# An earlier staged load, redealt weight splits and later GpSimd side jobs in an attention and expert kernel

**Profiler page.** How to read it: one execution, slowest core, us unless ns; L and a number is a source line. 1 busy time by engine, 2 the same in 40 slices (tenths; PEclk the granted TensorE clock), 3 DMA queues, 4 the chain that set the end, 5 groups by cost and what they waited for, 6 DMA issues and landing times.

```text
span 466.1 us, 8603 instructions
## 1 busy us (share of the span) xinstructions
PE 401.6 (86%) x3009; PEld 226.4 (49%) x3009; DVE 313.4 (67%) x635; ACT 228.0 (49%) x408; POOL 211.4 (45%) x251
## 2 busy tenths in 40 slices
PE   3789984889879879878988878999998999999991
PEld 3244532334544446433544345565655666666660
DVE  7678594359888878998887853789844444444441
ACT  2445663577574757736777545345222323232320
POOL 2395952543227934368252862110510646464332
PEclk9999998699999999997999979999999999999997
DMA  8456489268942588945446201995531454434210
GB/s 269 159 131 143 164 237 227 91 184 212 257 112 90 175 190 261 288 133 169 128 137 213 62 1 46 344 358 202 148 123 46 73 96 72 89 65 87 27 20 0
DMA packets 46192, 67.96 MB, mean 146 GB/s; under 512 B 5380, under 2 KB 33668, under 8 KB 46152
## 3 DMA queue, kind: packets, MB, share of 16 engines
q1 hardware_dynamic: 31064, 36.74, 27.8%
q10 hardware_dynamic: 9936, 22.55, 14.8%
q0 software_dynamic: 5152, 8.14, 8.9%
HBM read 43.14 MB, written 25.18 MB: 147 GB/s over the span
## 4 chain that ended last, share of the span: by engine, by line
PE 57%; DVE 16%; ACT 6%; POOL 6%; DMA 5%; issue 5%; SPq 3%; ACTq 1%; DVEq 0%; POOLq 0%
PE bank L1504 35%; PE bank L1660 5%; PE bank L1644 4%; DVE mx L1137 3%; PE bank L1615 3%; DMA stage<-in_down 2%; PE bank L1885 2%; DMA qk_d<-W 2%; ACT W L887 2%; PE bank L1592 1%; SPq L532 1%; DVE x_sb L1182 1%; DVE rowg L1238 1%; POOL W L740 1%; POOL W L759 1%
## 5 line engine op out<-in xcount | busy, mean ns | idle before, releaser
L887 ACT ACTIVATE W<-bank 128x512 f32<-128x512 f32 (+1 forms) x176 | 93.8, 562 | 63.5 <-PE bank L1644 42.4
L1137 DVE TENSOR_REDUCE mx<-bank 128x1 f32<-128x384 f32 (+3 forms) x176 | 105.2, 633 | 26.2 <-PE bank L1617 22.5
L1504 PE MATMUL bank<-W 128*128 128x256 f16 (+2 forms) x756 | 104.7, 291 | 4.5 <-DVE x_sb L1182 1.8
L1504 PEld LDWEIGHTS bank<-W 128*128 128x128 f16 x756 | 73.0, 99 | 37.8 <-issue 8.2
L759 POOL TENSOR_SCALAR_AFFINE_SELECT W<-W 128x512 f32<-128x512 f32 x64 | 48.7, 764 | 86.9 <-ACT W L887 86.8
L1644 PE MATMUL bank<-W 128*128 128x512 f16 (+3 forms) x256 | 64.1, 308 | 20.1 <-ACT W L887 18.8
L1504 PE MATMUL bank<-W,h2T 128*128 x276 | 67.3, 380 | 0.8 <-issue 0.8
L830 POOL DMA_INDIRECT out<-h2T,sidx x23 | 36.3, 1578 | 64.1 <-DVE h2T L1474 63.8
L1615 PE MATMUL bank<-W 126*128 126x128 f16 (+3 forms) x208 | 53.6, 309 | 5.2 <-DVE mx L1137 4.7
L1660 PE MATMUL bank<-W 128*32 128x128 f32 (+3 forms) x512 | 49.6, 462 | 4.5 <-POOL W L759 4.4
L1644 PEld LDWEIGHTS bank<-W 128*128 128x128 f16 x256 | 21.5, 98 | 58.5 <-ACT W L887 36.7
(11 more groups left out here) (173 smaller groups left out, 557.3 us busy)
## 6 DMA issues: line engine op xcount, KB each, us to landing
w_d<-rowg ACTq DMA_DIRECT2D x18, 512.0 KB, 3.8
W<-w_d SPq DMA_DIRECT2D x18, 512.0 KB, 8.0
stage<-in_gup ACTq DMA_DIRECT2D x14, 512.0 KB
qk_d<-W SPq DMA_DIRECT2D x48, 128.0 KB
W<-qk_d SPq DMA_DIRECT2D x32, 192.0 KB, 5.5
stage<-in_down ACTq DMA_DIRECT2D x7, 512.0 KB
x_sb<-in_x SPq DMA_DIRECT2D x4, 512.0 KB, 8.9
h_d<-gbb SPq DMA_DIRECT2D x4, 512.0 KB, 4.6
```

The costliest lines, as they stand in the source:

```text
L887: a.activation(PT[j][:, i:i + m, :], t_bank(N)[:, 0:m * w].rearrange("p (i n) -> p i n", i=m), ACT.Exp).then_inc(s_exp, 1)
L1137: v.tensor_reduce(mx_v[:, b % 2, hp0 // 4, par, i:i + m, t], s_bank(N)[:, 0:m * w].rearrange("p (i n) -> p i n", i=m), AX.X, ALU.max).then ...
L1504: i = t_.matmul(outp, l, r, start=(n == 0), stop=(n == len(prods) - 1), **kw)
```

**Starting point.**

| | before |
|---|---|
| median of 3 runs | 470.62 us (469.96 to 471.55) |
| profiled execution, its own time | 467.88 us |
| span of the profile | 466.1 us |
| TensorE matmuls busy | 401.6 us (86%) |
| VectorE busy | 313.4 us (67%) |
| ScalarE busy | 228.0 us (49%) |
| GpSimd busy | 211.4 us (45%) |
| mean granted TensorE clock | 0.969 of full speed |

**Reference program.**

```python
# x: 4 batches x 512 tokens x 256; 16 heads of 16; 8 experts, hidden 512, top 1
mod = (_silu(c) @ wmod).reshape(4, 6, 1, -1)       # sa, ca, ga, sb, cb, gb
h = _layernorm(x) * (1 + ca) + sa
q, k, v = split(h @ Wqkv.T + bqkv)
attn = softmax(causal(q @ k.T * 16 ** -0.5)) @ v
x = x + ga * (attn @ Wout.T + bout)
h = _layernorm(x) * (1 + cb) + sb
score = sigmoid(top-1 router logit of h)
routed = (up(h * score) * silu(gate(h * score))) @ down_of_the_top_expert
shared = silu(h @ shared_gate) * (h @ shared_up) @ shared_down
x = x + gb * (shared + routed)
```

**Modification.** SyncE issues the third staged load before the second half of the second batch's queries and keys instead of behind them and the modulation rows. The 27 splits are dealt 8, 6, 6 and 7 over the loops instead of 6, 6, 8 and 7. GpSimd does its side jobs two steps later than the other engines' tables say, but for `stats1`, `stats2` and `bias`.

```diff
 SPLITS = {-1: {},
-          0: {6: 0, 12: 1, 18: 2, 25: 3, 32: 4, 39: 5},
-          1: {2: 6, 9: 7, 16: 8, 23: 9, 30: 10, 37: 11},
-          2: {1: 12, 6: 13, 11: 14, 16: 15, 21: 16, 26: 17, 31: 18, 36: 19},
+          0: {6: 0, 12: 1, 18: 2, 23: 3, 28: 4, 33: 5, 38: 6, 43: 7},
+          1: {5: 8, 12: 9, 19: 10, 26: 11, 33: 12, 40: 13},
+          2: {3: 14, 10: 15, 17: 16, 24: 17, 31: 18, 38: 19},
           3: {1: 20, 5: 21, 8: 22, 14: 23, 18: 24, 23: 25, 28: 26}}
...
+def gpsimd_jobs(b, n):
+
+    if b < 0:
+        return side_jobs(b, n)
+    prompt = ("stats1", "stats2", "bias")
+    return ([j for j in side_jobs(b, n - 2) if j[0] not in prompt]
+            + [j for j in side_jobs(b, n) if j[0] in prompt])
...
             stacks(1, 0)
+            stage_load(2)
             qk_out(1, 1)
             stacks(1, 1)
             sp.wait_ge(s_md, 16)
             mod_rows(0)
-            stage_load(2)
...
-                    for job, c, k in side_jobs(b, n):
+                    for job, c, k in gpsimd_jobs(b, n):
```

**After the run.** Faster: a run takes 1.6% less time than it did.

| | before | changed |
|---|---|---|
| median of 20 runs each | 470.24 us | 463.25 us |
| ratio, with its 95% interval | | 0.9835 (0.9811 to 0.9858) |
| profiled execution, its own time | 467.88 us | 461.35 us |
| span of the profile | 466.1 us | 459.6 us |
| TensorE, VectorE busy | 401.6, 313.4 us | 398.2, 313.6 us |

The change makes the kernel 7 us faster by the medians and 7.8 us by the ratio. The busy time of the engines hardly moves, so the gain is waiting that went away. Where it went can be read by cutting the traces at the first exponential of each loop on ScalarE (the 1st, 45th, 89th and 133rd of 176) and at the start of the last one. The lines of the changed kernel are 9 higher than those of before for the same statement.

A forecast was written before the change was run, and what follows sets the result against it. The prediction took TensorE to work through each loop in order, held in loop 0 by one late transfer. Its terms, 2.5 + 1 + 1.5 + 1 - 0.5 = 5.5 us faster, gave 465.2 us, between 460.5 and 469.3.

The forecast's parts named there:

- The staged load: Loop 0: third load issued about 11 us sooner ends ScalarE's 7.1 us wait; the stretch gives 2 to 3 us.
- the clock: Loop 0: the granted TensorE clock of 0.82 recovers, giving about 1 us more.
- The second gate: Loop 0, step 22: TensorE also needs the maxima's reload, issued only at 82.28 us, so not all is gained.
- The splits: Two more splits in loop 0, two fewer in loop 2, where VectorE is busy 27.44 of 30 us: 1 to 2 us.
- GpSimd's order: Masks pass queued side jobs on GpSimd; of TensorE's 4.4 us of mask waits, 1 us is given back.
- The feared way to be slower: Loop 0 stacks 2 to 3 us later, modulation holding step 37 1 to 2 us per loop: 473 us; slower, chance 0.07.

**Why the total was nearly right, and its largest term wrong.**

The total was right by luck: 5.5 us were forecast, 7.0 measured, and 463.25 us lies within the range. (The 5.5 us taken off 470.6 give 465.1 us; the prediction says 465.2.) Its parts were not right, and two errors cancelled. In what follows a split is the cutting of a loaded unit of weights into two 16-bit halves by ScalarE and VectorE, and the maxima are the rows' maxima that SyncE stores in memory and reloads, once for each half of a loop. TensorE cannot start a half before its reload has landed.

**The staged load: 2 to 3 us, and 1 us more from the clock.** This step failed. It said that, with the load issued about 11 us sooner, the maxima's store would land 1 to 2.5 us earlier. The load moved alone left the time at 0.9998 of before (0.9971 to 1.0025), which excludes more than 1.4 us, and taking it out of the changed kernel left 463.1 us where 463.8 were measured with it on the same chip. (An earlier series of four runs without it had 0.9889 of before, 0.9815 to 0.9964, too wide to tell.) ScalarE's 7.1 us wait did go, but TensorE then waited 7.8 us for the maxima's reload and reached step 22 of loop 0 at 85.2 instead of 85.7 us. The second gate had been named; the error was to grant the load 3 to 4 us in front of it. The load in front delays the second stacks and the modulation rows, and the maxima's store stands behind both in SyncE's order: it was issued at 75.1 us instead of 71.2. With the store taken in front of them the wait moved on, to the modulation rows and then to the next loop's reload, and the loop took 61.1 us as before. The clock did not recover either: 0.82 from 80 to 105 us with and without the change.

**The splits: 1 to 2 us, out of a busy VectorE in loop 2.** Alone they gave nothing that can be measured: 1.0014 of before (0.9967 to 1.0061). In the one profile of the splits alone loop 2 lost 1.3 us and loop 1, which the sum left out, 1.7; but the changed kernel's own two profiles differ by 1.2 us in either loop, and VectorE was as busy from 190 to 220 us as before (27.5 and 27.4 of 30 us). So the forecast relief in loop 2 is at the edge of what the profiles can tell. What the splits are worth lies for the most part in loop 1, and only together with GpSimd's order.

**GpSimd's order: 1 us, from TensorE's mask waits.** This term was the most undersized. The order means that GpSimd does its side jobs two steps later, so that the masks of the diagonal blocks, for which TensorE waits, pass in front of them. The 4.4 us of direct mask waits fell to 0.8, as said, but the chain of waits of before had more to show: a stretch of 16.4 us in loop 1 with nothing but GpSimd on it, in which the masks stood behind side jobs. With the order taken out of the changed kernel, 3.7 us of the gain are lost.

**What none of the terms had: they do not add.** This is the main cause of the outcome. GpSimd's order alone made the kernel 0.31% slower, the splits alone changed nothing measurable, and both without the load gave 463.1 us against 471.6, ratio 0.984 (0.981 to 0.9869), which is the whole gain within the intervals. Loop 1 shows it: 60.8 us before, 62.8 with the order alone, 59.2 with the splits alone, 56.0 with both; and loop 2 starts at 175.8, 176.1, 173.1 and 171.4 us. The traces read as two paths that meet at the start of loop 2, of which the later one counts. One runs over GpSimd's stretch, which the splits alone leave whole, so that a reload issued 5.5 us sooner lands before it is needed: TensorE does not wait for it. The other runs over the maxima's store and reload, which the order alone leaves slow: the store's 16 KB took 7.8 us among stacks and weights, and TensorE waited 3.9 us for the reload. With two splits of loop 1 moved beside the order, so that their transfers left that spot, the store's wait fell by 2.3 us and the ratio from 1.0031 (1.0001 to 1.0061) to 0.9966 (0.9932 to 1.0001). That edit moved two splits and the work on VectorE with them, so how much of its gain is traffic and how much is VectorE's relief stays open. The splits also took away a third thing: before, the first path went on from GpSimd over VectorE's last low half of loop 1 and ScalarE's own queue, behind whose store and load ScalarE's exponentials stood idle for 3.8 us. No run prices it by itself.

**Loop 3** is a gain of GpSimd's order alone: 57.9 to 58.0 us in each of the four kernels without it, 55.0 to 55.6 in each of the seven profiles with it. Before, the mask of step 29 waited behind a modulation that itself waited for VectorE. GpSimd in loop 3 of before:

```profile
269.22 0.73 POOL L766 TENSOR_TENSOR rowg<-rowg,W 128x256 f32<-128x256 f32 x1 [1.13 <-DVE rowg L1197]
...
270.70 1.09 POOL L759 TENSOR_SCALAR_AFFINE_SELECT W<-W 128x512 f32<-128x512 f32 x1
```

The clock adds to it. From 262 to 278 us the granted clock is 0.79 before and 0.89 with the order and the splits. In both it falls to 0.50, which is 1.2 GHz: before for some 7 us, from 270 to 277 us, around the late mask, for which TensorE waited 2.0 us, and here for some 3.5 us, from 263 to 267 us. Before, and (second fence) with the order and the splits:

```profile
262.00:278.00 16.00, 11.81 (x70) 5.91 (x68) 9.65 (x18) 7.57 (x15) 12.06 (x14) 0.79 0.00 1
```

```profile
262.00:278.00 16.00, 14.12 (x108) 8.14 (x108) 10.93 (x19) 9.26 (x19) 8.59 (x12) 0.89 0.10 34
```

**The feared way to be slower**, a late modulation before step 37 that would cost 1 to 2 us in each loop, showed in the changed kernel only as TensorE waits for modulated rows of 0.5 us in one profile and 1.8 us, the longest 1.3, in the other.

**Open.** The rest behind the loops takes 178.0 us in the one profile of before and 180.7 us or more in all ten others, with each part of the change alone too. The profile of before is of an execution 2.4 us under its median, which may be most of it; that is not shown. The load and the splits together measured 0.9914 (0.9883 to 0.9945) and the splits alone 1.0014 (0.9967 to 1.0061), but their profiles stand the other way round, with spans of 467.2 and 465.5 us; whether the load helps where GpSimd's order is missing was not settled.

**What to carry to other kernels.**

A long wait for one transfer can be worth little while the DMA engines are near full: look which transfer stands behind it in the same queue, and which consumer comes next, before any gain is granted. Where a point waits for several paths, changes to each of them alone can measure as nothing or worse and together pay in full, so test them together as well as alone. On an in-order engine that is busy without a break, the question is which of its jobs someone waits for; putting these first adds no work, though here it paid in full only with the second path shortened too.

**What the runs showed of the hardware.**

A small store is as slow as the traffic around it. The maxima's 16 KB store landed in between 1.4 us (at 247.5 us, with idle DMA) and 11.1 us, median 3.7, in before. In loop 1 SyncE's wait for it fell from 7.2 to 4.9 us when two splits, and with them a store and a load of ScalarE's queue, were moved. The Trainium skill, "DMA: Bandwidth & Descriptors", section "Queues, rings and completion order", states that the semaphore increment of a transfer lands only after every earlier write of the same DMA engine, across its queues. The traces agree with that, but do not tell it from a plain sharing of the bandwidth.

The issue of a load can hold the engine whose queue issues it. In before, ScalarE's queue spent 2.06 us on the load at 172.53 us; its other six loads from the same line took 0.41 to 0.76 us. SyncE's queue issued the reload and the next stores of queries and keys in the same time. ScalarE's next exponential started only behind the load's issue.

Two pauses behind the loops stay open. With the splits alone, VectorE and ScalarE both need TensorE's matmuls that end at 331.03 us, and start 3.6 us later:

```profile
327.81 3.22 PE L1504 MATMUL bank<-W 128*128 128x256 f16 x28
...
334.58 0.76 DVE L1285 SCALAR_TENSOR_TENSOR W<-bank,gbb 128x256 f32<-128x256 f32 x2 [4.70 <-remote]
334.64 1.15 ACT L960 ACTIVATE W<-W 128x512 f16<-128x512 f32 x2 [9.51 <-remote]
```

In before the same two instructions start at 335.04 and 335.10 us, right when those matmuls end (335.00 us). In the changed kernel VectorE starts 0.9 us after the end (331.10 us) of the ScalarE activation that it reads. GpSimd issues eight gathers by index around these times in all three, and no run isolates the cause.
